# Layer 1's key stacks over all 128 rows, loads of the opening in another order, and two products of zeros fewer

## The chip, the cores and the metric
The kernel runs on all 8 cores of one Trainium2 chip, two dies of four cores. The cores do not talk to each other. The metric is the device time in microseconds of the slowest core. In each core five engines work side by side: TensorE (matrix products into PSUM), VectorE, ScalarE, GpSimd and SyncE, which here only issues transfers. ScalarE issues some transfers too, on a queue of its own.

## The reference
Two gated transformer layers over x of 4 x 512 x 256 in float32, with cross attention to a context of the same size, 16 heads of 16 channels. Layer 0 rotates queries and keys and has a dense FFN with binarized weights; layer 1 has a plain attention with a mask per pair and an FFN of eight experts (two per token) and a shared part.

```python
x = x + jnp.tanh(g_xattn[0]) * _L0_xattn_ref(_layernorm(x, axis=-1), ctx_1024, ...)
x = x + jnp.tanh(g_ffn[0]) * _L0_ffn_ref(_layernorm(x, axis=-1), ...)
x = x + jnp.tanh(g_xattn[1]) * _L1_xattn_ref(_layernorm(x, axis=-1), ctx_1024, ctx_1024, mask, ...)
x = x + jnp.tanh(g_ffn[1]) * _L1_ffn_ref(_layernorm(x, axis=-1), ...)
...
key_ = k @ W_k + b_k                                     # layer 1
scores = jnp.einsum('bhqd,bhkd->bhqk', query, key_) / np.sqrt(D_K)
```

## The kernel before, in words
Each core takes 256 tokens of one batch entry and all 512 context rows of it. The order of all work on every engine is one list written out by hand (`ORDER`); each engine walks it and takes its own part of each step. Its names: `WD` is one product of zeros on TensorE (a 128 x 128 tile of zeros by 512 columns, bf16), which computes nothing; `BR` spreads the value biases, `TK` and `TQ` the rotary tables, from `consts` and the tables; `kp`, `qp`, `v` are the projections of keys, queries and values; `N` is the layer norm, `T` its transposes; `KH` and `QH` split keys and queries into a rounded high part and a rest (`k_hi`, `k_lo`, `q_hi`, `q_lo`); `KS` and `QS` stack these; `MAX` are scores for the row maxima; `SC` are scores, `PV` the weighted values; `U0`, `D0`, `U1`, `D1` are the FFN.

A key stack `KS.l.ft.half` (line 473) builds for four heads an operand of 64 rows each: high, high, low and bias rows. The pair j = 0, 1 takes rows 32i to 32i+31 of `k_hi` and of `k_lo`, i = 2 half + j, against the same rows of the 0/1 matrix `sel`; all other rows of `sel` for that i are zero. So a step is four TensorE products with 32 rows by 512 columns, two for the high part, then two for the low. There are four such steps in each layer. The copy out of PSUM is made by ScalarE or VectorE, and the `MAX` and `SC` products (64 rows) read it.

In the opening, TensorE waits for a tile of zeros, runs `WARM_START` = 14 products of zeros (line 679) and one more (`WD.9`, line 688), then `BR` (line 750), which needs `consts`, `TK` (line 743), which needs `consts` and the key table, `kp.0.0` (line 430), which needs `ctx` and the first columns of wk, then `T` (line 711), `TQ`, and `qp` (line 446). ScalarE, behind its issues, waits for `consts`, makes `spread`, `tanhg` and `sel`, copies what `BR` and `TK` gave, and then scales half of the normalised x (line 805). VectorE starts with the statistics of x (line 982).

SyncE's queue has, in order: first columns of wk, `consts`, `ctx` in two parts, `mask8`, the other columns of wk, wv, the other columns of wq, `rows`, and then the large loads. ScalarE's has x, the key table (`tab_k`), the query table (`tab_q`), the first columns of wq.

Of the kernel before, what the change touches and what calls it, by code (L numbers as in the profile page):

```python
# [37 lines left out]
HEADS, HD = 16, 16  # L38
# [14 lines left out]
LOWEST = -3e38  # L53
SCALE = HD ** -0.5
PROB_SLOTS = 4
WARM_START = 14
KHI, KLO, QHI, QLO = range(4)
EARLY_UNITS = 4
STAGES = 2
# [106 lines left out]
def bass_flamingo(nc, d, out):  # L166
    ctx = ExitStack()
    with ctx:
        def sb(name, shape, dt=F32, stack=ctx):
            return stack.enter_context(nc.sbuf_tensor(name, shape, dt))  # L170

        def sem(name):
            return ctx.enter_context(nc.semaphore(name))
# [3 lines left out]
        with ExitStack() as early:  # L177
# [3 lines left out]
            tab_k = sb("rope_keys", [P, 2, S], F32, early)  # L181
# [29 lines left out]
        sel = sb("sel", [P, 4, IN_BATCH, P], F32R)  # L211
        consts = sb("consts", [P, 2 * P + COLS])
# [17 lines left out]
        k_hi, k_lo = sb("k_hi", [P, S], F32R), sb("k_lo", [P, S], F32R)  # L230
# [39 lines left out]
        def wait_full(eng, key):  # L270
            eng.wait_ge(region_full[uses[key][0]], uses[key][1] + 1)

        def wait_free(eng, key):

            eng.wait_ge(region_free[uses[key][0]], uses[key][1] + 1)

        def filled(ins, key):
            ins.then_inc(region_full[uses[key][0]], 1)
# [4 lines left out]
        def view(key):  # L283
            return VIEW[uses[key][0]]
# [7 lines left out]
        cols_in, rows_in, rt_in = sem("cols_in"), sem("rows_in"), sem("rt_in")  # L292
        tabk_in, tabq_in = sem("tabk_in"), sem("tabq_in")
# [32 lines left out]
        def staged(name):  # L326
            n = LOADS.index(name)
            return stage[n % STAGES], stage_in[n % STAGES], n
# [9 lines left out]
        def first_columns(eng, w):  # L338

            eng.dma_start(w_att[:, W[w], :, 0:P], d[f"l0_w{w}"][:, 0:P].rearrange("(k p) n -> p k n", p=P)).then_inc(w_first[w], 16)  # L340
# [3 lines left out]
        @block.sync  # L344
        def _(sp):
            def load(dst, src, s):
                sp.dma_start(dst, src).then_inc(s, 16)

            def weight(l, w):
                load(w_att[:, W[w]], d[f"l{l}_w{w}"].rearrange("(k p) n -> p k n", p=P), w_in[w])  # L350

            def other_columns(w):
                load(w_att[:, W[w], :, P:], d[f"l0_w{w}"][:, P:].rearrange("(k p) n -> p k n", p=P), w_in[w])

            def load_stage(name):
                buf, s, n = staged(name)
                if n >= STAGES:

                    sp.wait_ge(stage_free[n % STAGES], n // STAGES)
                if name == "masks":  # L360
                    load(buf[:, 0:QT * S].bitcast(I32).rearrange("p (t k) -> p t k", t=QT),
                         d["mask_q"].rearrange("(t p) k -> p t k", p=P), s)
                    load(buf[:, QT * S:].bitcast(I32).rearrange("p (t k) -> p t k", t=KT),
                         d["mask_k"].rearrange("(t p) k -> p t k", p=P), s)
                elif name.startswith("units"):
                    j = int(name[5:])
                    load(buf[:, :].rearrange("p (u c) -> p u c", u=4), d["units"][2 * j:2 * j + 2].rearrange("e j p c -> p (e j) c"), s)
                else:
                    load(buf[:, :].rearrange("p (k n) -> p k n", k=CT if name == "w1T" else HT),
                         d[name].rearrange("(k p) n -> p k n", p=P), s)  # L370

            first_columns(sp, "k")
            load(consts[:, :], d["consts"], cols_in)
            for c in range(CT):
                load(ctx_t[:, c, :], d["ctxT"][c * P:(c + 1) * P, :], ctx_in[c])
            load(mask8[:, :], d["mask8"], mask_in)
            other_columns("k")
            weight(0, "v")
            other_columns("q")
            load(rows[:, :, :], d["rows"].partition_broadcast(P), rows_in)  # L380
            for name in LOADS[:STAGES]:
                load_stage(name)
            weight(0, "o")
            load(w_rt[:, :, :], d["w_router"].rearrange("(k p) n -> p k n", p=P), rt_in)

            for e in plan:
                if e[0] in ("M", "ML"):
                    part, l, b = ("M", "ML").index(e[0]), *e[1:]
                    n = BATCHES * l + b
                    if part == 0:  # L390
                        sp.wait_ge(mhi_ok, n + 1)
                    else:
                        wait_free(sp, ("M", l, b))
                    r = SUM_ROWS + part
                    load(q_op[r:r + STACK + 1:STACK, 2 * b:2 * b + 2, :].rearrange("p g (t n) -> p (g t) n", n=P).bitcast(F32),
                         m_rows[:, n % 2, part, :].bitcast(F32), mrow_in[n % 2])
                elif e[0] == "LW":

                    w = e[1]
                    wait_full(sp, {"k": ("KP", 0, 1), "q": ("QP", 0, 1), "v": ("V", 0, 1), "o": ("OP", 0, 1)}[w])  # L400
                    weight(1, w)
                elif e[0] == "LD":
                    load_stage(e[1])
            for t in range(QT):

                sp.wait_ge(x_ok, QT + t + 1)
                load(out[t * P:(t + 1) * P, :], x[:, t, :], out_done)
            sp.wait_ge(out_done, 16 * QT)

        @block.tensor  # L410
        def _(pe):
            def before(key):

                region, n = uses[key]
                if n:
                    pe.wait_ge(region_free[region], n)
                return VIEW[region]
# [47 lines left out]
            def stack_keys(l, ft, half):  # L465
                key = ("KS", l, ft, half)
                o = before(key)
                pe.wait_ge(klo_ok, 2 * l + ft + 1)
                for which, src in ((KHI, k_hi), (KLO, k_lo)):
                    for j in range(2):  # L470
                        i = 2 * half + j
                        rows_i = slice(2 * HD * i, 2 * HD * (i + 1))
                        mm = pe.matmul(o[:, j, :], sel[rows_i, which, i, :], src[rows_i, :], start=(which == KHI), stop=(which == KLO))  # L473
                filled(mm, key)
# [207 lines left out]
            pe.wait_ge(g_zero, 1)  # L682
            warm(WARM_START)
            for e in plan:
# [20 lines left out]
                elif kind == "T":  # L705
                    pe.wait_ge(cols_in, 16)
                    o = before(e)
                    for t in range(QT):
                        pe.wait_ge(xn_ok[t], a[0] + 1)
                        for c in range(CT):  # L710
                            mm = pe.transpose(o[:, c * Q + t * P:c * Q + (t + 1) * P], xn[:, t, c * P:(c + 1) * P], ident[:, :])
# [11 lines left out]
                elif kind == "E":  # L723
                    l, b = a
                    wait_free(pe, ("O", l, b))
                    transposed(e, [o_heads[:, b % 2, t * P:(t + 1) * P] for t in range(QT)])
                elif kind == "OF":
                    l, ft = a
# [4 lines left out]
                elif kind in ("TK", "TQ"):  # L733

                    o = before(e)
# [3 lines left out]
                    for j in (1, 0):  # L739
# [3 lines left out]
                        mm = pe.matmul(out_j, spread[0:HD, :], table[0:HD, j, :], start=True, stop=True)  # L743
                    filled(mm, e)
                elif kind == "BR":

                    o = before(e)
                    pe.wait_ge(cols_in, 16)
                    for j in range(2 * CT):
                        mm = pe.matmul(o[:, j * P:(j + 1) * P], cols[:, C_BV + j:C_BV + j + 1].to_broadcast([P, P]), ident, start=True, stop=True)  # L750
                    filled(mm, e)
                elif kind == "A1":

                    o = before(e)
                    pe.wait_ge(sizes_ok, 1)
                    for h in range(HT):
                        mm = pe.matmul(o[:, h:h + 1], size1[:, h * P:(h + 1) * P], ones[:, 0:1], start=True, stop=True)
                    filled(mm, e)
                elif kind == "A2":

                    o = before(e)
                    pe.wait_ge(sizes_ok, 2)
                    mm = pe.matmul(o[:, 0:D], ones[:, :], size2[:, :], start=True, stop=True)
# [11 lines left out]

        @block.scalar
        def _(act):
            act.dma_start(x[:, :, :], d["x"].rearrange("(t p) n -> p t n", p=P)).then_inc(x_in, 16)
            act.dma_start(tab_k[0:HD, :, :], d["tab_k"][0:HD]).then_inc(tabk_in, 16)
            act.dma_start(tab_q[0:HD, :, :], d["tab_q"][0:HD]).then_inc(tabq_in, 16)  # L780
            first_columns(act, "q")
            act.wait_ge(cols_in, 16)
# [14 lines left out]
            for e in plan:  # L797
# [8 lines left out]
                elif kind == "KH":  # L806
                    l, ft = a
# [12 lines left out]
                elif kind == "QH":  # L820
                    l, ft = a
# [11 lines left out]
                elif kind == "KS":  # L833
                    l, ft, half = a
# [8 lines left out]
                elif kind == "QS":  # L843
                    l, ft, half = a
# [5 lines left out]
                elif kind == "T":  # L850
                    n = a[0]
                    wait_full(act, e)
                    o = view(e).rearrange("p (c n) -> p c n", c=CT)
# [4 lines left out]
                elif kind == "M":  # L858
                    l, b = a
# [6 lines left out]
                elif kind == "SC":  # L866
                    l, b, kt = a
                    s = BATCHES * KT * l + KT * b + kt
                    if l and b in MASKED_ON_DVE:

                        wait_free(act, e)
                        o = probs[:, s % PROB_SLOTS, :, :, :].rearrange("p b h n -> p (b h n)")
# [10 lines left out]
                    o = probs[:, s % PROB_SLOTS, :, :, :].rearrange("p b h n -> p b (h n)")  # L883
                    bias = {"bias": key_bias[:, kt:kt + 1]} if l == 0 else {}
                    drained(act.activation(o, view(e), ACT.Exp, scale=SCALE, **bias), e)  # L885
                elif kind == "PV" and a[2] == KT - 1:
                    l, b = a[0], a[1]
                    key = ("O", l, b)
# [6 lines left out]
                elif kind == "OF":  # L895
                    l, ft = a
# [4 lines left out]
                elif kind == "OP":  # L901

                    l, t = a
# [17 lines left out]
                elif kind == "SG":  # L921

                    j = a[0]
# [6 lines left out]
                elif kind == "U0":  # L930
                    j = a[0]
                    act.wait_ge(u0_half, j + 1)
                    o = view(e).rearrange("p b (h n) -> p (b h) n", h=2)
# [496 lines left out]
```

## Time and profile before
| | us |
|---|---|
| median of 3 runs | 171.27 (170.46 to 173.14) |
| time of the profiled execution | 169.83 |
| its span on the slowest core (core 3) | 168.1 |
| spans of the other cores | 161.3 to 164.4 |
| TensorE busy on core 3 | 161.0 (96%) |

The span is the time from the first to the last instruction of a core. "PEclk" in a view by stretches is the clock that TensorE was granted, 1.00 for 2.4 GHz and 0.50 for 1.2 GHz. PE is TensorE's products, PEld its loads of weights, DVE VectorE, ACT ScalarE, POOL GpSimd, SP SyncE; a q behind the name is the sequencer, which issues transfers. L473 is line 473 of the kernel. A float32 product shows as two instructions.

### The profile page before, as it was taken

The numbers are of one execution on the slowest core, as the hardware profiler recorded it, in microseconds if no ns is written. First come the engines' busy times: TensorE is split into PE (matmuls) and PEld (weight loads), VectorE is DVE, ScalarE is ACT, GpSimd is POOL, SyncE is SP. The second block draws the span as 40 slices with busy tenths as digits, with TensorE's granted clock in tenths as the row PEclk, the third lists the DMA queues.
The fourth block names the chain that finished last, engine by engine and source line by source line (L and its number), as shares of the span: only waits on it lengthen the run. The fifth ranks groups of instructions, "written<-read, shape, count | busy, mean of one in ns | idle before, by whom it ended". The sixth has DMA issues, their size and how long they took to land.

```text
span 168.1 us, 3082 instructions; the slowest of 8 cores (161.3 to 168.1 us)
## 1 busy us (share of the span) xinstructions
PE 161.0 (96%) x1080; PEld 101.0 (60%) x1080; DVE 109.0 (65%) x275; ACT 95.3 (57%) x144; POOL 69.5 (41%) x67
## 2 busy tenths in 40 slices
PE   6999989999999999999999999999979889999996
PEld 2546436554444467887635543344435579999993
DVE  1426999979853047757386366898993435499573
ACT  3553576996898627803452055466975245966660
POOL 5130013589859936305900005910025290799000
PEclk9999999999999999999985555999999999999999
DMA  5899800903257001000000070000291000000001
GB/s 140 203 219 239 288 17 10 289 22 126 66 194 253 0 16 47 4 0 2 2 0 0 2 225 29 2 2 0 66 391 50 0 4 0 6 0 0 0 4 62
DMA packets 9263, 12.51 MB, mean 74 GB/s; under 512 B 768, under 2 KB 5760, under 8 KB 9248
## 3 DMA queue, kind: packets, MB, share of 16 engines
q1 hardware_dynamic: 8640, 11.83, 22.9%
q10 hardware_dynamic: 608, 0.49, 1.0%
q8 instruction: 9, 0.15, 0.3%
q14 instruction: 6, 0.05, 0.1%
HBM read 11.99 MB, written 0.26 MB: 73 GB/s over the span
## 4 chain that ended last, share of the span: by engine, by line
PE 88%; DVE 4%; issue 4%; ACT 2%; POOL 1%; DVEq 0%; ACTq 0%; POOLq 0%
PE ps L557 10%; PE ps L513 9%; PE ps L635 8%; PE ps L645 8%; PE ps L688 7%; PE ps L538 7%; PE ps L497 5%; PE ps L430 4%; PE ps L679 3%; PE ps L532 3%; PE ps L578 2%; PE ps L565 2%; PE ps L473 2%; PE ps L446 2%; PE ps L743 2%
## 5 line engine op out<-in xcount | busy, mean ns | idle before, releaser
L1101 DVE CUSTOM_DVE_ANT_0 junk<-ps,m_add_q 128x512 bf16<-128x512 f32 x32 | 20.8, 689 | 7.2 <-PE ps L513 6.7
L513 PE MATMUL ps<-k_op,q_op 64*128 64x512 f32 x64 | 23.1, 521 | 0.5 <-DVE max_q L1101 0.4
L1101 DVE CUSTOM_DVE_ANT_0 junk<-ps,m_key 128x512 bf16<-128x512 f32 x32 | 20.6, 687 | 2.4 <-PE ps L513 2.0
L1256 POOL TENSOR_SCALAR units_late<-stage 128x1024 fp32r<-128x1024 f32 x6 | 6.7, 1125 | 34.0 <-DMA stage<-in_units 34.0
L557 PE MATMUL ps<-probs,values 128*17 128x256 f32 x256 | 18.3, 383 | 0.2
L885 ACT ACTIVATE probs<-ps,key_bias 128x1024 f32<-128x1024 f32 x16 | 17.2, 1113 | 0.7 <-PE ps L538 0.6
L538 PE MATMUL ps<-q_op,k_op 64*128 64x256 f32 x128 | 15.7, 326 | 0.8 <-DVE probs L1110 0.8
L538 PEld LDWEIGHTS ps<-q_op,k_op 64*128 64x128 f32 x128 | 10.7, 195 | 9.7 <-issue 7.5
L513 PEld LDWEIGHTS ps<-k_op,q_op 64*128 64x128 f32 x64 | 9.7, 207 | 10.8 <-issue 6.8
L688 PE MATMUL ps<-idle 128*128 128x512 bf16 x48 | 15.5, 392 | 0.2 <-DVE q_lo L1068 0.2
L1258 POOL TENSOR_TENSOR units_late<-stage,units_late 128x1024 fp32r<-128x1024 f32 x6 | 15.0, 2494 | 0.5
L1197 DVE TENSOR_TENSOR hid<-sq,hid 128x512 fp32r<-128x512 f32 x10 | 9.8, 975 | 7.0 <-ACT hid L968 6.8
L885 ACT ACTIVATE probs<-ps 128x1024 f32<-128x1024 f32 x8 | 8.2, 1024 | 7.3 <-PE ps L538 7.3
L1209 DVE SCALAR_TENSOR_TENSOR x_tok<-ps,gate,x_tok 128x256 f32<-128x256 f32 x20 | 8.7, 477 | 2.7 <-PE ps L645 2.4
L873 ACT ACTIVATE probs<-probs 128x1024 f32<-128x1024 f32 x8 | 8.4, 1058 | 2.8 <-DVE probs L1110 2.7
L497 PE MATMUL ps<-w_att,ctx_t 128*128 128x256 f32 x32 | 10.0, 448 | 0.0
L1282 POOL TENSOR_TENSOR rstd<-var_e,minus_half 128x2 f32<-128x2 f32 x4 | 3.0, 744 | 17.0 <-DVE var_e L994 17.0
L557 PEld LDWEIGHTS ps<-probs,values 128*17 128x17 f32 x256 | 5.1, 96 | 7.7 <-issue 3.3
L1258 POOL TENSOR_TENSOR units_early<-stage,units_early 128x1024 fp32r<-128x1024 f32 x4 | 9.5, 2363 | 0.3
L1110 DVE TENSOR_TENSOR probs<-ps,m_add_k 128x1024 f32<-128x1024 f32 x8 | 9.3, 1217 | 0.2 <-issue 0.2
L1122 DVE RECIPROCAL rec<-ps 128x8 f32<-128x8 f32 x8 | 1.6, 205 | 11.1 <-PE ps L565 11.0
L1338 POOL TENSOR_TENSOR w_size<-stage 128x1024 f32<-128x1024 f32 (+1 forms) x2 | 3.1, 1544 | 12.7 <-ACT stage L929 12.6
(172 smaller groups left out, 343.0 us busy)
## 6 DMA issues: line engine op xcount, KB each, us to landing
stage<-in_units SPq DMA_DIRECT2D x5, 1024.0 KB, 5.4
stage<-in_w1T SPq DMA_DIRECT2D x1, 1024.0 KB, 13.4
stage<-in_w2T SPq DMA_DIRECT2D x1, 1024.0 KB, 15.3
ctx_t<-in_ctxT SPq DMA_DIRECT2D x2, 256.0 KB, 6.1
w_att<-in_l_wv SPq DMA_DIRECT2D x2, 256.0 KB, 5.7
w_att<-in_l_wo SPq DMA_DIRECT2D x2, 256.0 KB, 8.6
stage<-in_mask_q SPq DMA_DIRECT2D x1, 512.0 KB, 3.6
stage<-in_mask_k SPq DMA_DIRECT2D x1, 512.0 KB, 5.9
```

The costliest lines, as they stand in the source:

```text
L497: mm = pe.matmul(view(key)[:, j * D:(j + 1) * D], ctx_t[:, c, t * P:(t + 1) * P], w_att[:, W["v"], c, :], start=(c == 0), stop=(c == CT - 1))
L513: filled(pe.matmul(o, q_op[half, g, t * P:(t + 1) * P], k_op[half, key_group(l, g), :], start=True, stop=True), key)
L538: mm = pe.matmul(o[:, a, (i // 2) * Q:(i // 2 + 1) * Q], k_op[half, key_group(l, g), kt * P:(kt + 1) * P], q_op[half, g, :], start=alone, ...
L557: mm = pe.matmul(o[32 * i:32 * i + VW, :], values[:, l, kt, IN_BATCH * b + i, :], probs[:, s % PROB_SLOTS, i % 2, i // 2, :], start=(kt == ...
L635: mm = pe.matmul(o[:, 0, f * Q:(f + 1) * Q], unit(e)[:, a, 0, c * EF + f * P:c * EF + (f + 1) * P], (xT_hi, xT_lo)[b][:, c, :], start=(f = ...
L645: mm = pe.matmul(unit_rows(e, t), hid1[:, b, e % 2, f, t * P:(t + 1) * P], unit(e)[:, a, 1, f * D:(f + 1) * D], start=(f == 0 and j == 0), ...
L688: pe.matmul(before(e), idle[:, :], idle[:, :].unsqueeze(1).to_broadcast([P, S // P, P]), start=True, stop=True)
L885: drained(act.activation(o, view(e), ACT.Exp, scale=SCALE, **bias), e)
L1101: drained(dve.tensor_tensor_reduce(junk[:, len(maxima) % 2, :], view(e), mask, 1.0, LOWEST, ALU.add, ALU.max, max_q[:, l, col:col + 1]), e)
L1110: drained(dve.tensor_tensor(o, view(e).rearrange("p b (h n) -> p (b h) n", h=2), m_add_k[:, kt, :].unsqueeze(1).to_broadcast([P, IN_BATCH, ...
L1197: dve.tensor_tensor(hid1[:, 1, n % 2, :, :], sq1[:, n % 2, :, :], hid1[:, 0, n % 2, :, :].bitcast(F32), ALU.subtract).then_inc(h1_ok, 1)
L1258: pool.tensor_tensor(unit(e)[:, 1], src, unit(e)[:, 0].bitcast(F32), ALU.subtract).then_inc(unit_ok, 1)
```

## The change
Four edits. In layer 1, each product of a key stack takes all 128 rows of `k_hi` or `k_lo` and of `sel`; a step still has four products, now ordered high, low for j = 0 and then for j = 1. Layer 0's are unchanged. `consts` leaves SyncE's queue and becomes the first transfer on ScalarE's; `tab_k` stays second there, x becomes third. With that, `ctx` stands directly behind the first columns of wk on SyncE's queue. `WARM_START` is 12 in place of 14.

```diff
--- before.py
+++ after.py
@@ -53,7 +53,7 @@
 LOWEST = -3e38
 SCALE = HD ** -0.5
 PROB_SLOTS = 4
-WARM_START = 14
+WARM_START = 12
 KHI, KLO, QHI, QLO = range(4)
 EARLY_UNITS = 4
 STAGES = 2
@@ -370,7 +370,6 @@
                          d[name].rearrange("(k p) n -> p k n", p=P), s)
 
             first_columns(sp, "k")
-            load(consts[:, :], d["consts"], cols_in)
             for c in range(CT):
                 load(ctx_t[:, c, :], d["ctxT"][c * P:(c + 1) * P, :], ctx_in[c])
             load(mask8[:, :], d["mask8"], mask_in)
@@ -466,6 +465,14 @@
                 key = ("KS", l, ft, half)
                 o = before(key)
                 pe.wait_ge(klo_ok, 2 * l + ft + 1)
+                if l:
+
+                    for j in range(2):
+                        i = 2 * half + j
+                        pe.matmul(o[:, j, :], sel[:, KHI, i, :], k_hi[:, :], start=True, stop=False)
+                        mm = pe.matmul(o[:, j, :], sel[:, KLO, i, :], k_lo[:, :], start=False, stop=True)
+                    filled(mm, key)
+                    return
                 for which, src in ((KHI, k_hi), (KLO, k_lo)):
                     for j in range(2):
                         i = 2 * half + j
@@ -775,8 +782,9 @@
 
         @block.scalar
         def _(act):
+            act.dma_start(consts[:, :], d["consts"]).then_inc(cols_in, 16)
+            act.dma_start(tab_k[0:HD, :, :], d["tab_k"][0:HD]).then_inc(tabk_in, 16)
             act.dma_start(x[:, :, :], d["x"].rearrange("(t p) n -> p t n", p=P)).then_inc(x_in, 16)
-            act.dma_start(tab_k[0:HD, :, :], d["tab_k"][0:HD]).then_inc(tabk_in, 16)
             act.dma_start(tab_q[0:HD, :, :], d["tab_q"][0:HD]).then_inc(tabq_in, 16)
             first_columns(act, "q")
             act.wait_ge(cols_in, 16)
```

## Rows read from the trace of the kernel before
**Rows 1.** Spans and mean granted clock of four of the eight cores.
```profile
core 1: 164.4 us, clock 0.979
...
core 3: 168.1 us, clock 0.949
...
core 5: 161.3 us, clock 1.000
...
core 7: 162.4 us, clock 1.000
```

**Rows 2.** Stretches of core 3: length, busy PE, PEld, DVE, ACT, POOL, then PEclk.
```profile
86.00:88.00 2.00, 2.00 (x7) 0.76 (x6) 1.96 (x8) 0.57 (x1) 0.00 (x0) 0.80 0.00 0
...
104.00:106.00 2.00, 2.00 (x20) 0.89 (x19) 1.56 (x5) 1.25 (x2) 2.00 (x1) 0.93 0.00 0
```

**Rows 3.** The same view, core 1.
```profile
88.00:90.00 2.00, 2.00 (x8) 1.13 (x7) 1.47 (x5) 0.96 (x2) 0.00 (x0) 0.51 0.00 0
...
94.00:96.00 2.00, 2.00 (x9) 1.45 (x9) 1.28 (x4) 0.27 (x1) 0.00 (x0) 0.78 0.01 2
```

**Rows 4.** The same view of stretches, core 6.
```profile
86.00:88.00 2.00, 2.00 (x9) 0.87 (x8) 2.00 (x7) 0.40 (x1) 0.00 (x0) 1.00 0.00 0
```

**Rows 5.** Timeline of the opening, core 7.
```profile
0.72 0.49 ACTq L778 DMA_DIRECT2D x_tok<-in_x  x1
...
1.28 4.84 PE L679 MATMUL ps<-idle 128*128 128x512 bf16 x14 [1.28 <-DVE ps L1011]
...
5.47 0.75 DVE L982 BATCH_NORM_STATS2 stats<-x_tok 128x6 f32<-128x256 f32 x2 [3.93 <-DMA x_tok<-in_x]
...
5.95 0.38 PE L688 MATMUL ps<-idle 128*128 128x512 bf16 x1
...
7.49 1.16 PE L750 MATMUL ps<-consts 128*128 128x128 f32 x8 [1.16 <-DMA consts<-in_consts]
...
11.55 0.52 ACT L805 ACTIVATE xn<-xn,rstd 128x256 f32<-128x256 f32 x1
```

**Rows 6.** Timeline of the opening: core 3 (two rows), core 1, core 5.
```profile
1.27 5.14 PE L679 MATMUL ps<-idle 128*128 128x512 bf16 x14 [1.27 <-DVE ps L1011]
...
6.47 1.05 PE L750 MATMUL ps<-consts 128*128 128x128 f32 x8
...
6.89 1.05 PE L750 MATMUL ps<-consts 128*128 128x128 f32 x8
...
6.29 1.16 PE L750 MATMUL ps<-consts 128*128 128x128 f32 x8
```

**Rows 7.** Timeline of TensorE before the fall, core 3: start, length (us), instruction.
```profile
83.82 0.49 PE L473 MATMUL ps<-k_hi,sel 32*128 32x512 f32 x2
...
84.48 0.56 PE L513 MATMUL ps<-k_op,q_op 64*128 64x512 f32 x2
85.20 0.60 PE L688 MATMUL ps<-idle 128*128 128x512 bf16 x2 [0.17 <-DVE q_lo L1068]
...
86.61 0.50 PE L473 MATMUL ps<-k_hi,sel 32*128 32x512 f32 x2
```

**Rows 8.** Chain that ended last, core 6: start, length (us), work.
```profile
75.88 0.66 PE ps L473 x4
```

**Rows 9.** The same view, core 7: opening, and one expert's up products.
```profile
8.65 1.91 PE ps L743 x4
10.56 1.91 PE ps L430 x4
...
148.09 2.74 PE ps L635 x24
```

**Rows 10.** DMA issues of the opening, core 7: KB each, us from issue to landing.
```profile
ctx_t<-in_ctxT SPq DMA_DIRECT2D x2, 256.0 KB, 6.7
...
consts<-in_consts SPq DMA_DIRECT2D x1, 145.5 KB, 6.2
...
rope_keys<-in_tab_k ACTq DMA_DIRECT2D x1, 64.0 KB, 6.0
```

## Prediction
> **What bounds the kernel now.** I read the spans of the cores first, then TensorE's granted clock by stretches of two microseconds, then the timeline of TensorE where the clock falls, then the opening of the program, then the chain of waits. The metric is the slowest core. Its span is 168.1 us, but cores 5 and 7 need only 161.3 and 162.4 us for the same instructions [rows 1]. The reader is to see that the two long cores, 3 and 1, are the two with a clock below 1.000. On core 3 the granted clock goes from full to half (2.4 to 1.2 GHz) inside 86 to 88 us and comes back inside 104 to 106 [rows 2]; on core 1 it is at half from 88 to 94 us and back to full inside 94 to 96 [rows 3]. Core 6 passes the same place at 1.00 [rows 4].
>
> What that costs: the work from the first product that needs consts (line 750) to the end takes 161.3 - 6.29 = 155.0 us on core 5 and 162.4 - 7.49 = 154.9 on core 7, but 168.1 - 6.47 = 161.6 on core 3 and 164.4 - 6.89 = 157.5 on core 1 [rows 1, 5, 6]. So the half clock costs 6.6 us on core 3 and 2.5 us on core 1. All else in this kernel that sets the end is TensorE's own program, and the same on all cores.
>
> What TensorE did before the fall [rows 7]: it was not idle (0.17 us is the one gap marked), but it ran the second layer's key stacks, four products of 32 rows by 512 columns each, and score products of 64 rows, with only two products of zeros over all 128 rows between them. By the span's own time, 169.83 us, 169.83 - 168.1 = 1.7 us lie around the span. The median of the runs shown is 171.27, 1.4 us more, and the lowest is 170.46: no shown run is near 162.4 + 1.7 = 164.1, the time of a chip on which no core falls. So I read the fall as what sets the time in each of them, on one core or another; for the profiled execution the rows show it.
>
> **The change: keys over all rows.** Each of the four KS steps of layer 1 keeps its four products, but each now takes 128 rows in place of 32. The price: a step takes 0.66 us now, with its 32-row products pairwise side by side [rows 8]. No row shows 128-row fp32r products of 512 columns; the nearest are the expert products, 24 of 256 columns in 2.74 us [rows 9], 0.114 each, so 0.228 for 512 columns and 0.91 us for four. That is +0.25 a step. Three steps lie in TensorE's unbroken order and are paid in full; the fourth (83.82 us on core 3) stands ahead of the 0.17 us gap before the next product of zeros, which takes most of it [rows 7]. Sum +0.8 us; I take +0.7. Bounds: 0 (a step with full rows costs no more than now) and +1.0 (all four in full).
>
> The Trainium skill (TensorE: Matmul & The Clock Gate, Part 3, on packing small matmuls) says that products in different row groups run at the same time and that a 32-row product alone lasts as long as a 128-row one. By it, a pair would take the time of one, a step 2 x 0.213 = 0.43 us, and the change would cost +0.43 a step. The trace does not show that full overlap: 0.66 us for four [rows 8]. By the rule the sum would be 0.9 us dearer, not of the other sign.
>
> What it buys: the two key steps directly ahead of the fall (83.82 and 86.61 us on core 3 [rows 7]) hold 4 x 512 columns each that now drive all rows. Ahead of the fall the only 128-row work from the first of them on was 0.43 us of zeros; now it is 0.43 + 2 x 0.91 = 2.2 us. Both falls stand at this place in the order and none at any other, which speaks for the thin products as their cause. Against it: core 6 ran the same order at 1.00 [rows 4], and layer 0 has key steps of 32 rows too, which cores 5 and 7 pass with a mean clock of 1.000 [rows 1]; what tips one core and not the other is not in the rows. I take the fall as gone; if it is not, nothing of the 6.6 us comes back.
>
> **The change: the opening.** TensorE starts with products of zeros at 1.27 us. At full clock one takes 512 / 2.4 GHz = 0.213 us, at half 0.427; 14 took 4.84 to 5.14 us on cores 7 and 3 [rows 5, 6]. Two fewer, on these cores at full clock, free 0.43 us, up to 0.85 where it rises late. On cores 3 and 1 the first real product (line 750) followed directly: 6.47 and 6.89 us. On cores 5 and 7 it waited for consts: 6.29 and 7.49 us [rows 5, 6].
> Consts (145.5 KB) were second on SyncE's queue and landed 6.2 us after issue on core 7 [rows 10], just ahead of 7.49. Now they are first on ScalarE's queue, at 0.72 us, where an issue takes 0.49 us [rows 5]. In that place x, 256 KB, was there for VectorE at 5.47 us [rows 5]; consts are smaller, so 5.4 us is the upper bound. TensorE is ready at 5.95 + 0.21 - 0.43 = 5.7 us on core 7, later elsewhere. So line 750 starts by TensorE's own order: 5.7 on core 7, 6.04 on core 3, 6.46 on core 1; where the clock rises still later, at most 1.27 + 13 x 0.427 = 6.8. The slowest core is what counts: 7.49 becomes 6.5, a gain of 1.0 us, between 0.4 (as on core 3) and 1.75 (as on core 7).
>
> What is late next. The first row table comes second on ScalarE's queue as before, behind 145.5 KB instead of 256; it landed 6.0 us after its issue at 0.72 + 0.5, at 7.2 [rows 5, 10], and is wanted 1.16 us after line 750, now at 7.6 on the slowest core: covered. ctx, issued one step (0.49 us) earlier, was there 6.7 us after its issue at 0.72 + 2 x 0.49 = 1.7, at 8.4 us, and is wanted at 6.46 + 1.16 + 1.91 = 9.5 [rows 9, 10]: covered. x moves from first to third, behind 209.5 KB. From 0.72 us, 256 KB took until 5.47 and 320 KB (x and the table) until 7.2; the 465.5 KB ahead of and with x make about 7.5 to 8. x feeds statistics and normalising, 2.6 us long, up to ScalarE's step at line 805, which began at 11.55 us because ScalarE was then free, not because of x [rows 5]. It now wants x's statistics at 11.55 - 1.0 = 10.5, and x gives 10.1 to 10.6. So x costs 0 to 0.1 us; if it lands at 9, as late as ctx's second part, 1.1 us, and the opening gains nothing. Behind that step on ScalarE stand the copies of xnT and of the query table, and the products of line 446 wait for them. The query table and wq move back one step on ScalarE's queue (0.49 us) and are wanted from 12 us on. The mask, wk, wv and the later loads of SyncE move forward by one step and are waited for later than they land.
>
> **Sum.** Slowest core without a fall: 6.5 + 155.0 + 0.7 = 162.2 us, plus 1.7 around it: 163.9, rounded up to 164.0 for x. Against 162.4 without the fall the two edits nearly cancel (-0.3 us); against the profile's 168.1 the step is -5.9, and all of it hangs on the clock.
>
> **Rivals.**
> (a) The fall stays: a 32-row product may keep the engine as busy as a 128-row one, and then the change alters nothing at this place. For it: the engine is hardly idle there, and core 6 has full clock with the same order. Then 171.3 - 0.4 (opening, as on core 3) + 0.7 to 1.3 (key steps, some at half clock): 171.9, same. From 169 to 173, as the runs shown. The Trainium skill (same page, on HAM oscillation) lays a return to half rate to idle time between bursts of products, which is this rival; the trace has falls with no gap over 0.17 us ahead, so it bears the rule out only in part.
> (b) The fall stays but is short, as on core 1: 162.2 + 2.5 + 1.7 = 166.4, faster.
> (c) The fall is gone, but it is gone too in the runs of before that mine is held against; six of eight cores had none. Then 164.0 against 164.1: same. Against it: four executions of before, all above 169.8.
> (d) The other side: the clock falls and stays down longer. Core 3 lost 6.6 us by 17 us at half clock, 0.39 per us; the median run's 171.27 then stands for about 18 us. From 28 us on it is slower than before by over 2%: 162.2 + 28 x 0.39 + 1.7 = 174.8. For it: four full-row products at half clock take 1.8 us, so the stretch behind the fall grows. Against it: on both cores the clock came back within 17 us.
> (e) As forecast, but x is late by 1.1 us: 165.0, still faster.
>
> **Chances.** Forecast 0.50 (its own range 162.8 to 165.3: keys 0 to +1.0, opening slot 6.0 to 6.8, x to 0.3), (e) 0.07, (b) 0.05, (a) 0.24, (c) 0.07, (d) 0.07. Measurement of this kernel tells about 2% from no change. Faster: 0.50 + 0.07 + 0.05 = 0.62. Same: (a) and (c) = 0.31. Slower: 0.07. The time is that of the forecast, 164.0. The range must reach into (a), so it goes from 162.5 to 171.8.
>
> **What would show it.** The granted clock of all eight cores between 80 and 110 us: 1.00 on all, or the forecast's main term is gone. Spans of all cores within 161 to 162.5. The products at line 750 starting at 5.7 to 6.8 us, right behind a product of zeros, with no wait for consts. VectorE's statistics starting near 7.5 us, ScalarE's step at line 805 not waiting for them. The key steps of layer 1 at 0.9 us. I am wrong if one core still falls at 87 to 88 us, whatever the rest does.

## The result, and the profile after

The changed kernel takes 165.66 us (165.12 to 166.79, 4 executions), the kernel before 171.22 us (170.46 to 173.14, 4 executions). The ratio is 0.970, with an interval of 0.963 to 0.977. A ratio leaves disturbed executions out; on the chips of the experiments that rule drops most executions of before in which the clock fell, so below I give medians and ranges.

The spans and mean clocks, against [rows 1]:

```profile
core 0: 162.4 us, clock 1.000
core 1: 165.0 us, clock 0.990
...
core 4: 165.0 us, clock 0.990
...
core 7: 162.6 us, clock 1.000
```

No core is near 168 us. The two longest, cores 1 and 4, still have a clock below 1.000. Where, the stretches of core 1 show (length, busy PE, PEld, DVE, ACT, POOL, then PEclk), against [rows 2, 3]:

```profile
10.00:12.00 2.00, 0.41 (x1) 0.00 (x0) 1.38 (x6) 0.00 (x0) 0.66 (x1) 1.00 1.06 350
12.00:14.00 2.00, 1.34 (x8) 1.08 (x8) 1.73 (x3) 1.09 (x2) 1.71 (x6) 1.00 0.97 331
14.00:16.00 2.00, 2.00 (x7) 1.38 (x6) 0.00 (x0) 0.59 (x1) 0.00 (x0) 0.62 0.95 321
16.00:18.00 2.00, 2.00 (x4) 0.90 (x3) 0.96 (x3) 0.00 (x0) 0.00 (x0) 0.52 1.00 340
18.00:20.00 2.00, 2.00 (x10) 1.52 (x8) 1.65 (x4) 0.93 (x2) 0.00 (x0) 1.00 0.21 57
...
86.00:88.00 2.00, 1.83 (x12) 1.33 (x12) 1.60 (x3) 0.96 (x2) 1.01 (x1) 1.00 0.00 0
```

From 86 to 88 us the clock is 1.00, and so it is on all eight cores from 80 to 110 us: the fall of before is gone. But there is another, inside 14 to 18 us, and ahead of it TensorE did only 0.41 us of work in 10 to 12. The opening of core 1 says why, with two rows of core 7 at the end, against [rows 5, 6]:

```profile
1.27 4.20 PE L686 MATMUL ps<-idle 128*128 128x512 bf16 x12 [1.27 <-DVE ps L1019]
...
5.53 1.05 PE L757 MATMUL ps<-consts 128*128 128x128 f32 x8
...
9.95 0.75 DVE L990 BATCH_NORM_STATS2 stats<-x_tok 128x6 f32<-128x256 f32 x2 [8.41 <-DMA x_tok<-in_x]
...
12.66 0.63 PE L718 MATMUL ps<-consts,xn 128*128 128x128 f32 x4 [2.25 <-DVE xn L1016]
...
6.77 1.06 PE L757 MATMUL ps<-consts 128*128 128x128 f32 x8
...
11.50 0.60 PE L718 MATMUL ps<-consts,xn 128*128 128x128 f32 x4
```

Line 757 (750 before) starts at 5.53 us, right behind the products of zeros and with no wait for consts. The transposes of line 718 (711 before) then wait 2.25 us for the normalised x: its statistics start only at 9.95 us. On core 7 the same transposes start when TensorE reaches them. The transfers of core 1 (KB, us from issue to landing), and below them x on the same core in the kernel before:

```profile
ctx_t<-in_ctxT SPq DMA_DIRECT2D x2, 256.0 KB, 4.7
...
x_tok<-in_x ACTq DMA_DIRECT2D x1, 256.0 KB, 8.2
...
consts<-in_consts ACTq DMA_DIRECT2D x1, 145.5 KB, 3.3
...
rope_keys<-in_tab_k ACTq DMA_DIRECT2D x1, 64.0 KB, 4.0
```

```profile
x_tok<-in_x ACTq DMA_DIRECT2D x1, 256.0 KB, 3.8
```

On this core consts now land 3.3 us after their issue in place of 5.1, the key table 4.0 in place of 4.9, ctx 4.7 in place of 6.4. x, issued a microsecond later than before, needs 8.2 us in place of 3.8. VectorE's statistics, which wait for x, start at 8.52 to 9.95 us on the eight cores. The two cores on which line 757 starts first, 4 at 5.45 and 1 at 5.53 us, have x last, and these two fall.

The key steps of layer 1 on core 0, against [rows 7]:

```profile
84.44 0.47 PE L472 MATMUL ps<-k_hi,sel 128*128 128x512 f32 x1
84.75 0.39 PE L473 MATMUL ps<-k_lo,sel 128*128 128x512 f32 x1
84.98 0.39 PE L472 MATMUL ps<-k_hi,sel 128*128 128x512 f32 x1
85.22 0.40 PE L473 MATMUL ps<-k_lo,sel 128*128 128x512 f32 x1
85.54 0.50 PE L520 MATMUL ps<-k_op,q_op 64*128 64x512 f32 x2
...
87.26 0.50 PE L472 MATMUL ps<-k_hi,sel 128*128 128x512 f32 x1
...
88.38 0.50 PE L520 MATMUL ps<-k_op,q_op 64*128 64x512 f32 x1
```

From the first product to the next score product a step now takes 85.54 - 84.44 = 1.10 and 88.38 - 87.26 = 1.12 us; before it was 84.48 - 83.82 = 0.66.

### The profile page after: what moved, and what is told of

It is laid out like the page before. It is cut to its first block, busy times and chain, and to the rows that moved or that the text cites. A ratio compares the mean times of both kernels' runs of the same rounds, so it can differ in the third digit from the quotient of the medians.

```text
span 165.0 us, 3078 instructions; the slowest of 8 cores (162.4 to 165.0 us)
## 1 busy us (share of the span) xinstructions
PE 156.1 (95%) x1078; PEld 100.4 (61%) x1078; DVE 108.6 (66%) x275; ACT 95.5 (58%) x144; POOL 69.5 (42%) x67
## 4 chain that ended last, share of the span: by engine, by line
PE 80%; DVE 6%; DMA 5%; issue 4%; ACT 2%; POOL 1%; ACTq 1%; DVEq 0%; POOLq 0%
PE ps L564 10%; PE ps L642 9%; PE ps L520 8%; PE ps L652 8%; PE ps L695 6%; PE ps L545 6%; DMA x_tok<-in_x 5%; PE ps L429 3%; PE ps L504 3%; PE ps L445 2%; PE ps L585 2%; PE ps L572 2%; PE ps L539 2%; PE ps L455 2%; PE ps L472 2%
## 5 line engine op out<-in xcount | busy, mean ns | idle before, releaser
L520 PE MATMUL ps<-k_op,q_op 64*128 64x512 f32 x64 | 20.3, 467 | 0.6 <-DVE max_q L1109 0.4
L545 PE MATMUL ps<-q_op,k_op 64*128 64x256 f32 x128 | 15.0, 314 | 0.8 <-DVE probs L1118 0.8
L545 PEld LDWEIGHTS ps<-q_op,k_op 64*128 64x128 f32 x128 | 10.2, 185 | 8.5 <-issue 6.3
L520 PEld LDWEIGHTS ps<-k_op,q_op 64*128 64x128 f32 x64 | 8.8, 183 | 9.6 <-issue 5.7
L429 PE MATMUL ps<-ctx_t,w_att 128*128 128x512 f32 x16 | 8.3, 612 | 0.0
```

The source lines that it names most:

```text
L429: mm = pe.matmul(view(key)[:, 0, :], w_att[:, W["k"], c, ft * P:(ft + 1) * P], ctx_t[:, c, :], start=(c == 0), stop=(c == CT - 1))
L520: filled(pe.matmul(o, q_op[half, g, t * P:(t + 1) * P], k_op[half, key_group(l, g), :], start=True, stop=True), key)
L545: mm = pe.matmul(o[:, a, (i // 2) * Q:(i // 2 + 1) * Q], k_op[half, key_group(l, g), kt * P:(kt + 1) * P], q_op[half, g, :], start=alone, ...
```

## The experiments

All times are medians with the range. The last column counts executions in which at least one core had a mean clock of 0.98 or lower. In the profiles 0.979, 0.969 and 0.949 came with a fall near 87 us, 0.980 and 0.970 with a long fall that began before 14 us; a single short fall before 25 us gives 0.99.

| kernel | us | executions with a core at 0.98 or lower |
|---|---|---|
| before, three chips | 170.44 (164.52 to 173.20); 170.55 (164.44 to 187.02); 170.55 (166.60 to 176.97) | 33 of 35 |
| changed (4 above, 5 on chip three) | 165.66 (165.12 to 166.79); 165.62 (165.45 to 167.25) | 0 of 9 |
| keys_only | 166.13 (165.66 to 171.44) | 1 of 5 |
| opening_only | 170.47 (169.09 to 170.74) | 4 of 4 |
| x_second | 169.86 (168.87 to 170.21) | 4 of 4 |
| keys_ft1 | 165.88 (165.83 to 166.38) | 0 of 4 |
| zeros_128 | 166.52 (165.23 to 184.34) | 1 of 10 |
| zeros_32 | 166.15 (164.92 to 169.90) | 1 of 10 |
| x_mid | 165.09 (164.80 to 165.40) | 0 of 4 |
| x_sp | 164.74 (164.41 to 164.93) | 0 of 4 |
| x_sp_thin | 169.01 (168.75 to 169.24) | 5 of 5 |
| thin_serial | 169.23 (165.66 to 169.78) | 5 of 5 |
| x_sp_ft1 | 164.40 (164.09 to 164.50) | 0 of 5 |

keys_only to keys_ft1 ran on one chip, zeros_128 to x_sp on a second, the last three and the changed kernel's second five on a third. The one execution of zeros_128 is that of 184.34 us, whose cores 4 to 7 had mean clocks of 0.81 to 0.96; no trace shows where they fell.

### The two halves of the change, each alone

`keys_only` is the kernel before with this alone:

```diff
+                if l:
+                    for j in range(2):
+                        i = 2 * half + j
+                        pe.matmul(o[:, j, :], sel[:, KHI, i, :], k_hi[:, :], start=True, stop=False)
+                        mm = pe.matmul(o[:, j, :], sel[:, KLO, i, :], k_lo[:, :], start=False, stop=True)
...
```

> The kernel before with one edit alone: layer 1's key stacks over all 128 rows; opening as before. Theory (thin products let the clock fall): no core falls to half clock at 87 us, spans 162.0 to 163.4 us (161.3 to 162.4 plus 0.7 to 1.0 for four longer steps), time 164.5 to 165.2. Rival (the fall does not come from the rows; the order of the loads shifted it): a core still falls near 87 us, time 170 to 173.

`opening_only` is the changed kernel without those lines.

> The changed kernel with the key stacks of layer 1 back at 32 rows: only the loads and the 12 products of zeros are changed. Theory: one or two cores fall at 86 to 89 us and lose 2.5 to 7 us, time 169 to 172. Rival (the opening did it): no fall there, time near 164.8.

The theory held in both as to the late fall. With the keys alone, four of five executions are at 165.7 to 167.4 us, above the 164.5 to 165.2 expected; with the opening alone all four are at 169 to 171. In the profile of opening_only two cores fall at the old place, with spans of 168.3 and 168.7 us; core 2:

```profile
86.00:88.00 2.00, 2.00 (x8) 0.83 (x7) 2.00 (x7) 0.11 (x1) 0.00 (x0) 0.77 0.00 0
...
104.00:106.00 2.00, 2.00 (x19) 0.75 (x17) 1.79 (x7) 1.31 (x3) 2.00 (x2) 0.96 0.00 0
```

This is [rows 2] again: down inside 86 to 88 us, up inside 104 to 106. So the key steps are what removed the late fall, and nothing in the opening did. It also prices the opening: with thin keys it changes nothing (170.47 against 170.44 us), with full ones the changed kernel's 165.66 stands against 166.13 of keys_only, about 0.5 us less with ranges that overlap.

The one long execution of keys_only, 171.44 us, is its profiled one, and it shows a second thing. TensorE on core 5:

```profile
6.58 0.38 PE L696 MATMUL ps<-idle 128*128 128x512 bf16 x1
8.92 1.71 PE L758 MATMUL ps<-consts 128*128 128x128 f32 x8 [1.96 <-DMA consts<-in_consts]
10.56 3.78 PE L751 MATMUL ps<-rope_keys,spread 16*128 16x512 f32 x4
```

The products of zeros are over by 6.8 us, consts are 1.96 us late on SyncE's queue, and the products behind that wait take twice their time: the four of line 751 take 3.78 us, where line 743 took 1.91 in [rows 9]. The core's mean clock is 0.970 and its span 169.7 us. A wait of TensorE in the opening can thus cost more than itself, and the kernel before, whose opening this is, was open to it too.

### Is it x?

```diff
-            act.dma_start(tab_k[0:HD, :, :], d["tab_k"][0:HD]).then_inc(tabk_in, 16)
             act.dma_start(x[:, :, :], d["x"].rearrange("(t p) n -> p t n", p=P)).then_inc(x_in, 16)
+            act.dma_start(tab_k[0:HD, :, :], d["tab_k"][0:HD]).then_inc(tabk_in, 16)
```

> The changed kernel with x second and the key table third on ScalarE's queue. Theory (x is what came late in the opening: landing at 8.7 to 9.9 us, and the wait for it is what let the clock fall at 14.4 us on two cores): x lands near 7.5 us, no core waits for it, no half clock before 20 us, slowest span 162.8, time 164.5, 0.993 of the changed kernel. Rival (the table is needed first, at about 7 us, and now lands at 8): line 750 waits for it by 1 us, time as the changed kernel's 165.7.

My theory was refuted: 169.86 us, 4 us worse than the changed kernel's 165.66. x itself came as forecast (VectorE starts on it at 7.68 us on core 1). The rival had the place right and the price far too low. TensorE on core 1, the same wait on core 0, and the stretches of core 1:

```profile
6.12 1.05 PE L757 MATMUL ps<-consts 128*128 128x128 f32 x8
9.20 1.95 PE L750 MATMUL ps<-rope_keys,spread 16*128 16x512 f32 x4 [2.03 <-issue]
...
9.51 1.95 PE L750 MATMUL ps<-rope_keys,spread 16*128 16x512 f32 x4 [2.13 <-issue]
```

```profile
8.00:10.00 2.00, 0.80 (x2) 0.48 (x3) 1.27 (x7) 0.00 (x0) 0.93 (x2) 1.00 1.00 327
...
12.00:14.00 2.00, 2.00 (x6) 0.89 (x5) 0.14 (x1) 0.67 (x2) 0.00 (x0) 0.56 0.95 334
...
22.00:24.00 2.00, 2.00 (x11) 1.33 (x9) 1.02 (x3) 0.05 (x1) 0.00 (x0) 0.88 0.00 0
```

TensorE waits 2.03 us for the key table (the view names no releaser, but the table landed 7.4 us after its issue at 1.72, at 9.1 us), and then the clock is at half from 12 us until inside 22 to 24. Its span is 168.4 us. Core 0 waits 2.13 us at the same place and keeps a clock of 1.00; its span is 164.2. So a wait does not decide alone. In the fourteen profiles of this study the clock of ten cores fell before 25 us, and each of them had waited 1.25 to 2.47 us in one piece in the opening; nine other cores had waited 1.26 to 2.13 us and did not fall. Nor does its length set that of the fall: 2.25 us ahead of line 718 in the changed kernel were followed by one short fall, 2.03 us ahead of line 750 here by one of about 10 us. What tips a core is not shown.

So the remedy to try is that no load of the opening is late. `x_mid` puts x on SyncE's queue between the two parts of ctx, `x_sp` ahead of both; ScalarE's queue keeps consts and both tables. The edit of `x_sp`:

```diff
-            act.dma_start(x[:, :, :], d["x"].rearrange("(t p) n -> p t n", p=P)).then_inc(x_in, 16)
...
             first_columns(sp, "k")
+            load(x[:, :, :], d["x"].rearrange("(t p) n -> p t n", p=P), x_in)
             for c in range(CT):
```

> The changed kernel with x on SyncE's queue between the two parts of ctx; ScalarE's queue has consts, key table, query table, wq. Theory (each wait of TensorE in the first 15 us costs itself and can bring a stretch at half clock): x lands near 6.5 to 7.5 us, table near 5 to 6, no wait over 0.3 us, no half clock before 25 us, slowest span 162.8, time 164.6 to 165.0. Rival (ctx, second part, is then late by 1 us at line 429): as the changed kernel or worse, 165.7 to 168.

> As x_mid, but x ahead of both parts of ctx on SyncE's queue. Theory: x at 5.5 to 6.5 us, ctx's first part at 7.5 and second at 8.5, wanted at 8.8 and 9.8: no wait, time 164.6 to 165.0. Rival: ctx late by 0.5 to 1.5 us, and half clock behind it, 166 to 169.

The main thing held in both: no mean clock below 1.00 on any core of the eight executions, and ranges of only 0.6 and 0.5 us. x_sp's 164.74 us lies in the range expected, x_mid's 165.09 just above it. The forecast of no wait held in x_sp's profile and not in x_mid's: there TensorE waits 1.26 us for ctx on core 1 and 0.7 us for x on cores 5 and 6, with no fall behind it. The last experiment shows a wait for ctx in x_sp's opening too.

### Which key steps, and what about them

Of layer 1's four key steps this kernel, otherwise the changed one, leaves full rows only in the last two (ft, 0 or 1, numbers the two blocks of 128 channels):

```diff
-                if l:
+                if l and ft:
```

> The changed kernel with full rows only in the second half of layer 1's key steps, the two directly ahead of the fall; the two earlier steps are back at 32 rows. Theory: no fall at 87 us, and the two thin steps give back 0.4 to 0.5 us: time 165.2. Rival (all four are needed): one core falls near 65 or 87 us, time 168 or more.

No late fall in four executions: the two steps directly ahead of the place are enough. The time, 165.88, is above the 165.2 expected: in each execution one core or two had 0.99. In the profile it is core 0, and its fall stands at a third place, TensorE first, then the stretches:

```profile
19.31 0.49 PE L480 MATMUL ps<-k_hi,sel 32*128 32x512 f32 x2
...
20.13 1.04 PE L520 MATMUL ps<-k_op,q_op 64*128 64x512 f32 x3
21.11 1.92 PE L429 MATMUL ps<-ctx_t,w_att 128*128 128x512 f32 x2
```

```profile
20.00:22.00 2.00, 1.86 (x7) 0.75 (x5) 1.98 (x7) 1.92 (x2) 0.00 (x0) 0.83 0.16 48
22.00:24.00 2.00, 2.00 (x5) 0.61 (x4) 0.78 (x3) 1.97 (x2) 0.00 (x0) 0.50 0.00 0
```

It comes right behind layer 0's key steps (line 480 here), which still have 32 rows in every kernel of this study. Core 0's x was 1.35 us late in the opening as well. One more core fell at this place, core 5 of opening_only, and it had waited 1.43 us for x; cores that run the same 32-row steps with no such wait pass it at 1.00. So the thin steps alone do not bring this fall; whether the late x would without them was not run.

Is it the rows, or only that TensorE does more there? Two kernels, with the changed opening, have 32-row products in all key steps and add products of zeros to the sums of the two last steps: two of 128 rows, or four of 32 rows.

```diff
...
+                if l and ft:
+                    for j in range(2):
+                        mm = pe.matmul(o[:, j, :], idle[:, :], idle[:, :].unsqueeze(1).to_broadcast([P, S // P, P]), start=False, stop=True)
```

```diff
...
+                if l and ft:
+                    for j, last in ((0, False), (1, False), (0, True), (1, True)):
+                        rows_i = slice(2 * HD * (2 * half + j), 2 * HD * (2 * half + j + 1))
+                        mm = pe.matmul(o[:, j, :], idle[rows_i, :], idle[rows_i, :].unsqueeze(1).to_broadcast([32, S // P, P]), start=False, stop=last)
```

> Key stacks of layer 1 back at 32 rows; in the two steps ahead of the fall, two products of zeros of all 128 rows (bf16, 512 columns, 0.43 us together) are added into the same sum. Opening as in the changed kernel. Theory (full-row work keeps the clock): no fall at 87 us, slowest span 163 to 165 (the opening as it is), time 165.5 to 166.5. Rival (the rows of the real products matter, or the falls are something else): time 169 to 171 as with the opening alone (170.47).

> The same with thin products: four products of zeros of 32 rows a step (twice the columns of the other, at least the same TensorE time, 0.45 to 0.66 us) in place of two of 128 rows. Theory (rows count, not busy time): falls at 86 to 89 us as with the opening alone, time 169.5 to 171.5. Rival (any TensorE work in that place fills it): no fall, time 165.5 to 166.5.

The first theory held; the second was refuted, and its rival came true. Thin zeros keep the clock up as well as full ones: 166.15 and 166.52 us, against 170.47 for the same kernel without them (opening_only, on the first chip). The step in zeros_32, core 0:

```profile
85.12 0.50 PE L472 MATMUL ps<-k_hi,sel 32*128 32x512 f32 x2
...
85.66 0.63 PE L476 MATMUL ps<-idle 32*128 32x512 bf16 x4
86.22 0.50 PE L516 MATMUL ps<-k_op,q_op 64*128 64x512 f32 x2
```

From the first real product to the next score product it is 86.22 - 85.12 = 1.10 us, the same length as the full-row step of the changed kernel. So 128 rows are not needed; work added in that place is enough. Whether the added 0.44 us of time would do it without any product was not run, so that rival stands. One execution of zeros_32 had a core at 0.98; it was not the profiled one, so its place is not known.

To keep the products and change only the length of the step, `thin_serial` orders the four 32-row products as the full-row ones are; `x_sp_thin` is its control (both on the x_sp opening). The key edit of `thin_serial`, against the changed kernel:

```diff
-                        pe.matmul(o[:, j, :], sel[:, KHI, i, :], k_hi[:, :], start=True, stop=False)
-                        mm = pe.matmul(o[:, j, :], sel[:, KLO, i, :], k_lo[:, :], start=False, stop=True)
+                        rows_i = slice(2 * HD * i, 2 * HD * (i + 1))
+                        pe.matmul(o[:, j, :], sel[rows_i, KHI, i, :], k_hi[rows_i, :], start=True, stop=False)
+                        mm = pe.matmul(o[:, j, :], sel[rows_i, KLO, i, :], k_lo[rows_i, :], start=False, stop=True)
```

> The x_sp kernel (opening without a late x) with layer 1's key stacks back at 32 rows: only the late place can fall now. Both theories: one or more cores with mean clock 0.949 to 0.979 in most executions, fallen at 86 to 89 us, time 167 to 171.

> As x_sp_thin, but each step's four 32-row products stand in the order of the full-row ones (high and low of j = 0, then of j = 1), so that products of the same rows follow each other and overlap less: same rows, same columns, 0.70 to 0.90 us in place of 0.66. Theory R (it is the rows that hold the clock): falls as in x_sp_thin, 167 to 171. Theory B (it is TensorE's busy time, which is why thin zeros helped too): no or few falls, 164.5 to 165.2.

In the control cores fell in all five executions. In its profile four do, at 84 to 88 us, and no core had waited in the opening: so the late fall needs no wait there. In thin_serial cores fell too, but it decides nothing, since the order did not lengthen the step. Its core 0, and the two fallen cores:

```profile
83.85 0.50 PE L474 MATMUL ps<-k_hi,sel 32*128 32x512 f32 x2
...
84.52 0.55 PE L522 MATMUL ps<-k_op,q_op 64*128 64x512 f32 x2
```

```profile
core 6: 163.5 us, clock 0.979
core 7: 167.5 us, clock 0.949
```

84.52 - 83.85 = 0.67 us, as before. Whether it is the columns, the busy time or the length of the step that counts stays open; only "thin work does not count" is refuted, by zeros_32.

### The best of both

`x_sp_ft1` is the changed kernel with x on SyncE's queue ahead of ctx and full rows in the ft = 1 steps only; `changed_again` is the changed kernel, on the same chip.

> Candidate for the best: x_sp with full rows only in the two key steps directly ahead of the place (ft = 1). Each of the two others is back at 0.66 us: 0.5 us less than x_sp. No fall late or early; slowest span 162.3, time 164.2. Rival: the first two steps matter too, and a core falls near 65 us, 167 or more.

> The changed kernel, unchanged, on this chip beside the others: 165.0 to 166.8 as before, with one or two cores at mean clock 0.99 from the opening. x_sp_ft1 is to beat it by 1.0 to 1.5 us.

164.40 us (164.09 to 164.50) against 165.62 (165.45 to 167.25): 1.2 us less, as forecast, and the ranges do not touch. Before took 170.55 us (166.60 to 176.97) there. The longest and the shortest core of x_sp_ft1, and TensorE on core 0 at line 430:

```profile
core 0: 162.6 us, clock 1.000
...
core 5: 161.1 us, clock 1.000
```

```profile
8.69 1.12 PE L430 MATMUL ps<-ctx_t,w_att 128*128 128x512 f32 x2
11.03 1.13 PE L430 MATMUL ps<-ctx_t,w_att 128*128 128x512 f32 x2 [1.22 <-DMA ctx_t<-in_ctxT]
```

On core 0 TensorE now waits 1.22 us for the second part of ctx, and no fall follows. The cores still differ by 1.5 us. On core 0 that is this wait and a later start of line 758, 5.79 us against 5.54 on core 5. On core 6 (162.3 us), which waits for no load, it is the start alone, 6.78 us: its 12 products of zeros took 5.28 us against 4.21.

## Why the prediction was right, and where its steps were not

**The fall is gone.** Right, and it is the main term: in the two profiles of the changed kernel no core falls near 87 us, in its nine executions no core has 0.98 or lower, and the keys alone did it. The reason given, that thin products let the clock fall, was only half right: added work takes the fall away also when it is thin (zeros_32). Here the forecast had some luck: it widened the rows because the rows were thought to count, and the step grew longer by it.

**The price of the keys.** The sum was nearly right, one of its parts was not. From line 757 to the end core 7 takes 162.6 - 6.77 = 155.8 us and core 0 162.4 - 6.68 = 155.7, core 6 156.0, against 155.0 before: +0.7 to 1.0, forecast +0.7. "+0.25 a step" is too small where a step is timed by itself: 1.10 in place of 0.66 us, +0.44. Inside it the products start 0.23 and 0.24 us apart, as priced from the stream of expert products; the first and the last take 0.31 and 0.32 each until the next begins. What of it reaches the end, the same stretches of core 7 show in both kernels. From the first step to the product of zeros ahead of the second it is 9.97 us in place of 9.71, from there to the third step 8.72 in place of 8.53, from the third to the fourth 2.81 in place of 2.80. The last one, to a later score product, first before, then after:

```profile
87.73 0.49 PE L473 MATMUL ps<-k_hi,sel 32*128 32x512 f32 x2
...
90.13 0.79 PE L513 MATMUL ps<-k_op,q_op 64*128 64x512 f32 x2
...
87.43 0.50 PE L472 MATMUL ps<-k_hi,sel 128*128 128x512 f32 x1
...
90.29 0.80 PE L520 MATMUL ps<-k_op,q_op 64*128 64x512 f32 x2
```

That is 2.86 in place of 2.40 us. So the four steps cost 0.26, 0.19, 0.01 and 0.46 us, 0.9 in all: the third is absorbed, as forecast, two cost about the forecast 0.25, and the last nearly double. The alternative in the prediction, +0.43 a step by the Trainium skill (TensorE: Matmul & The Clock Gate, Part 3), meets the +0.44 of the timed step by chance: it took a thin step at 0.43 us, which takes 0.66, and a full one at 0.85, which takes 1.10. Its sum, 0.9 us dearer, is not what reached the end.

**The opening slot.** Right for six of eight cores: "5.7 to 6.8 us, right behind a product of zeros". Line 757 started at 6.77 us on core 7, but at 5.45 and 5.53 on cores 4 and 1, on none with a wait for consts. The upper bound of 5.4 us for consts was kept (0.72 + 3.3 = 4.0 on core 1).

**x.** This is the step that failed. "So x costs 0 to 0.1 us; if it lands at 9 ... 1.1 us": it was there at 9.95 us on core 1, and TensorE waited 2.25 us. The 7.5 to 8 us put down for x do not follow from the prediction's own figures: 256 KB in 4.75 us and 320 KB in 6.5 us are 54 and 49 KB per us, and at these rates 465.5 KB are in at 9.4 to 10.1 us. The statistics started at 8.52 to 9.95 us on the eight cores. Nor did the estimate count that ctx and the other loads of SyncE move forward against x; how much of the delay is theirs no run separates. I had also compared it with the slowest core's slot, when the core where TensorE starts first is the one that waits. And I had no term for what a wait does to the clock: core 1's line 718 starts at 12.66 us against 11.50 on core 7, 1.2 us, and its half clock inside 14 to 18 brings the span to 165.0 us against 162.6. The opening, forecast as a gain of 1.0 us on the slowest core, brought about 0.5 us at most (166.13 for keys_only, 165.66 changed), and the time came out at 165.66 against 164.0.

**The rivals.** (e), x late, is what happened, at 165.66 us where it said 165.0: it had x at 9 us and lacked the clock. (a), (b) and (d), the fall stays, are refuted by the profiles of the changed kernel, and keys_only with opening_only shows that the keys did it. (c), executions of before without any fall, exists: 2 of 35, at 164.44 and 164.52 us. Against those the changed kernel is no faster, which is what its sum said (164.0 against 164.1).

## What to carry to other kernels

Where the slowest of eight cores sets the time, compare the cores first: a fall of the clock behind a short stretch of thin products can cost one core 6.6 us and the others nothing, and work added there can pay for itself, here 0.9 us for more than 4. Before moving a load forward, write down for every load that it passes when it lands and when it is wanted on the core that starts earliest, not the slowest. Check such an estimate against the rates that the rows show: here they gave the right time and the text did not. A wait of TensorE early in the program is to be priced with the half clock that may follow it.

## What the runs showed that I had not expected

The same order of work fell on some cores and not on others, in 33 of 35 executions of before on at least one of the eight, mostly with one of three mean clocks (0.979, 0.969, 0.949). A wait of 2.25 us from 10.4 us on was followed by a fall inside 14 to 16 us, more than a microsecond after TensorE was busy again; a wait of 2.03 us at 7 us by one of about 10 us (core 1 of x_second), and a wait of 2.13 us at the same place of the same run by none (core 0). The Trainium skill (TensorE: Matmul & The Clock Gate, HAM oscillation) ties the half rate to idle time between bursts. The openings agree in that all ten falls there came behind a wait, though not every wait brought one; the fall near 87 us came with no marked gap above 0.17 us ahead of it. And 1.22 us of waiting for ctx in the best kernel brought no fall at all. What the late fall needs is bounded only from one side: 0.44 us of added products a step take it away, and no run shows how little would.
